# Moving row sums out of the first stage of a fused graph-attention layer and fetching column groups there

## What was changed

The first stage's four row sums go (`FIRST_SUMS`); two column groups of chunk 0 are fetched there instead, the two others behind the first two early tiles. Twelve tiles are now "early": one sum right behind the first stage's last row, four before the exponential of the level table, five more before the logarithm, one behind it and one in block 9 of the first chunk. The remaining four tiles are summed in blocks 13, 17, 26 and 29. VectorE takes two of three heads' clamps in three of four blocks also in the second chunk. One gate product of the second edge chunk moves behind the transpose of the logarithm.

```diff
-FIRST_SUMS = [8, 9, 10, 11]
-EARLY_TILES = [4, 5, 6, 7, 0, 1, 2, 3]
-SUMS_AT = {14: 4, 15: 9}
-SQUARE_LOADS = 3
+EARLY_TILES = [4, 5, 6, 7, 8, 9, 10, 11, 0, 1, 2, 3]
+LAST_EARLY_AT = 9
+SUMS_AT = {12: 13, 13: 17, 14: 26, 15: 29}
+SQUARE_LOADS = 2
+SQUARES_AHEAD = 2
...
-    if b < NB and b % 4 != 3:
+    if b < 2 * NB and b % 4 != 3:
         return HEADS - 1
...
+            def first_square(g):
+                sp.wait_ge(S["mask_mm_done"], RING + g + 1)
+                load_square(RING + g, g, slice(0, BANK))
...
                 if jb == SLOTS + RING - 1:
-                    for n, i in enumerate(FIRST_SUMS):
-                        sp.wait_ge(S["mask_mm_done"], RING + n + 1)
-                        load(RING + n, t["adj"][i * P:(i + 1) * P, :])
+                    for g in range(SQUARES_AHEAD):
+                        first_square(g)
...
-            for g in range(BPG):
-                sp.wait_ge(S["first_sum"], g + 1)
-                load_square(RING + g, g, slice(0, BANK))
             for n, i in enumerate(EARLY_TILES):
...
                 load(n % RING, t["adj"][i * P:(i + 1) * P, :])
+                if n + SQUARES_AHEAD < BPG:
+                    first_square(n + SQUARES_AHEAD)
...
-                for i in range(3 * RING, NB):
-                    sums_tile(i)
+                sums_tile(3 * RING)
+                sums_tile(3 * RING + 1)
                 sp.wait_ge(S["lse_ready"], 1)
...
+                sums_tile(3 * RING + 2)
                 for g in range(BPG):
                     square(1, g)
+                    if g == 2:
+                        sums_tile(3 * RING + 3)
...
-                if 0 <= jb - SLOTS - 1 < RING:
-                    n = jb - SLOTS - 1
-                    act.wait_ge(loads[RING + n], 32)
-                    need(act, S["first_sum"], n)
-                    column_sums(FIRST_SUMS[n], RING + n, first_out).then_inc(S["first_sum"], 1)
...
+            early_sums(0, 1)
             for c in range(EARLY, NC):
                 nc.scalar.activation(nsT[:, c * BANK:(c + 1) * BANK], ps[:, c, :], ACT.Copy).then_inc(S["ns_early"], 1)
...
-            early_sums(0, 2)
+            early_sums(1, 5)
...
-                early_sums(2, 4)
+                early_sums(5, 7)
                 edge_candidate(0)
                 edge_out(0, "Z")
-                early_sums(4, 8)
-                sums_tile(12)
+                early_sums(7, 10)
                 edge_out(1, "R")
                 log_exp(0)
...
-                sums_tile(13)
+                early_sums(10, 11)
...
+                    if b == LAST_EARLY_AT:
+                        early_sums(len(EARLY_TILES) - 1, len(EARLY_TILES))
...
-                edge_gates(1, "HIZ")
+                edge_gates(1, "HI")
                 turn_lse()
+                edge_gates(1, "Z")
```

More of the change, by code:

```diff
@@ L149 @@
 ROW_LOADS = row_load(NB - 1)
-FIRST_TILES = ROW_LOADS + 2
+FIRST_TILES = ROW_LOADS + len(EARLY_TILES) // RING
 def tile_head(a, p):
@@ L289, in build @@
         score_rows = at(8704, BANK)
-        first_out = g_i[:, :, :].rearrange("p k c -> p (k c)").bitcast(BF16)
         gat_x = at(9216, NB * per_block // TPC).rearrange("p (b h f) -> p b h f", b=NB, h=HEADS)
@@ L353, in build @@
             first_diag diag_ready ns_mm edge_mm edge_read edge_vec edge_cand
-            warm_ready xT_in0 xT_in1 xT_in2 xT_in3 x_first gat_in gat_mm gat_out first_sum early_sum count_ready
+            warm_ready xT_in0 xT_in1 xT_in2 xT_in3 x_first gat_in gat_mm gat_out early_sum count_ready
             level_split unsat_ready dens_ready den_mm log_step log_exp lse_mm lse_ready lse_stored lse_in0 lse_in1 diag_rows_in0 diag_rows_in1
@@ L463, in sums_tile @@
                 def sums_tile(i):
-                    sp.wait_ge(S["early_sum"], i - 2 * RING + 1)
+                    sp.wait_ge(S["early_sum"], i - RING + 1)
                     load(i % RING, t["adj"][i * P:(i + 1) * P, :])
@@ L784, in early_sums @@
                     column_sums(EARLY_TILES[n], n % RING, sum_out).then_inc(S["early_sum"], 1)
+            act.wait_ge(S["mask_mm_done"], NB)
+            nc.scalar.activation(score_rows, ps[:, ROW_BANK, :], ACT.Copy).then_inc(S["rows_out"], 1)
+            early_sums(0, 1)
+            for c in range(EARLY, NC):
+                nc.scalar.activation(nsT[:, c * BANK:(c + 1) * BANK], ps[:, c, :], ACT.Copy).then_inc(S["ns_early"], 1)
             act.wait_ge(S["neg_ready"], NB)
@@ L829, in sums_tile @@
                     if i == 3 * RING:
-                        act.wait_ge(S["early_sum"], 2 * RING)
+                        act.wait_ge(S["early_sum"], len(EARLY_TILES))
                     else:
@@ L1107, in general @@
                 first_rows_out()
-                early_sums(2, 8)
+                early_sums(5, len(EARLY_TILES))
                 act.wait_ge(S["gate_ready"], 1)
```

## The computation

```python
hp = (node_adj > 0) @ hW                       # node_adj: adj without its diagonal
e_plus = leaky_relu(concat([hp, hm]) @ a, 0.2)
att = softmax(where(edge_adj > 0, e_plus, NEG_INF), axis=1)
support += (att * edge_adj) @ hW               # three heads
edge_out = gru(node_adj @ h, h); node_out = gru(support / 3, h)
x = layernorm(x + de * edge_out + dn * node_out)
A = adj + eye                                  # second layer
rowsum = A.sum(axis=1)
A_norm = rowsum[:, None] ** -0.5 * A * rowsum[None, :] ** -0.5
x = layernorm(x + A_norm @ (x @ W.T + b))
```

## Baseline

| what | value |
| --- | --- |
| time of the profiled execution | 388.14 us |
| span of its trace | 386.2 us |
| TensorE busy | 366.3 us (95%) |
| ScalarE busy | 278.2 us (72%) |
| VectorE busy | 266.1 us (69%) |
| first stage, products of the row blocks | 19.5 to 70.3 us |
| level denominators on TensorE | 90.8 to 101.4 us |
| first exponential of the body | 119.9 us |
| chain of work that ended last | TensorE 49%, ScalarE 25%, VectorE 10%, DMA 3% |

### Profiler output for the unedited kernel

One profiled execution on the slowest core, in us unless ns is written; L12 is line 12 of the kernel. 1 busy time (PEld: TensorE's weight loads), 2 busy tenths in 40 slices (PEclk: granted clock), 3 DMA queues, 4 the chain that ended last, 5 costly groups with the idle time before them and its releaser, 6 DMA issues.

```text
span 386.2 us, 3574 instructions
## 1 busy us (share of the span) xinstructions
PE 366.3 (95%) x1172; PEld 168.2 (44%) x1172; DVE 266.1 (69%) x469; ACT 278.2 (72%) x338; POOL 25.6 (7%) x32
## 2 busy tenths in 40 slices
PE   7999979999978998999999899999999999999991
PEld 3543334444533433444444444444445444555460
DVE  0699819045247999976899989999794755474153
ACT  3697498258787999999999999999996650401134
POOL 1000000100000003100000500003100001001022
PEclk9999998999989999999999999999999999999997
DMA  8999999997674022241565533333002339563003
GB/s 259 374 417 421 422 421 384 402 406 300 277 305 159 0 109 110 109 149 61 199 217 217 204 124 109 109 136 111 0 0 109 121 143 395 205 224 112 0 27 88
DMA packets 24700, 76.61 MB, mean 198 GB/s; under 512 B 2993, under 2 KB 8802, under 8 KB 18530
## 3 DMA queue, kind: packets, MB, share of 16 engines
q1 hardware_dynamic: 23378, 75.68, 51.2%
q10 hardware_dynamic: 1296, 0.63, 0.6%
HBM read 75.22 MB, written 1.07 MB: 198 GB/s over the span
## 4 chain that ended last, share of the span: by engine, by line
PE 49%; ACT 25%; DVE 10%; issue 9%; DMA 3%; ACTq 1%; POOLq 0%; SPq 0%; POOL 0%; DVEq 0%
PE ps L2098 13%; ACT arena L851 11%; PE ps L2046 11%; PE ps L1901 10%; ACT arena L844 10%; DVE arena L1444 4%; PE ps L1957 4%; PE ps L1920 3%; DVE arena L1427 2%; DMA ring<-in_adjT 2%; ACT arena L762 2%; PE ps L1982 1%; PE ps L2061 1%; PE ps L2063 1%; DMA ring<-in_adj 1%
## 5 line engine op out<-in xcount | busy, mean ns | idle before, releaser
L2046 PE MATMUL ps<-arena 128*128 128x512 f32 x384 | 170.9, 595 | 5.0 <-DVE arena L1444 5.0
L1444 DVE TENSOR_TENSOR arena<-arena,ring 128x1536 f32<-128x1536 f32 x64 | 112.4, 1756 | 9.3 <-ACT arena L851 9.2
L2046 PEld LDWEIGHTS ps<-arena 128*128 128x128 f32 x384 | 71.6, 190 | 96.6 <-issue 80.2
L851 ACT ACTIVATE arena<-arena 128x1536 f32<-128x1536 f32 x64 | 94.8, 1480 | 6.5 <-DVE arena L1427 2.9
L844 ACT ACTIVATE arena<-arena,neg_depth 128x512 f32<-128x512 f32 x116 | 77.2, 708 | 9.1 <-PE ps L2046 9.1
L2098 PE MATMUL ps<-ring,supT 128*128 128x512 f32 (+1 forms) x160 | 58.1, 507 | 0.0
L1901 PE MATMUL ps<-ring,x_nat 128*128 128x512 f32 x96 | 44.8, 618 | 2.2 <-DVE ring L1186 2.2
L1427 DVE TENSOR_SCALAR arena<-arena,neg_depth 128x512 f32<-128x512 f32 x76 | 36.4, 493 | 11.2 <-PE ps L2046 11.2
L2098 PEld LDWEIGHTS ps<-ring,supT 128*128 128x128 f32 x160 | 29.9, 190 | 24.7 <-issue 23.4
L1188 DVE TENSOR_REDUCE low<-ring 128x1 f32<-128x2048 f32 x16 | 36.6, 2286 | 0.5
L766 ACT ACTIVATE arena<-ring 128x2048 fp8e4<-128x2048 f32 x16 | 29.8, 1902 | 4.0 <-DVE ring L1186 4.0
(11 more groups left out here) (158 smaller groups left out, 282.3 us busy)
## 6 DMA issues: line engine op xcount, KB each, us to landing
ring<-in_adjT SPq DMA_DIRECT2D x48, 1024.0 KB, 7.1
ring<-in_adj SPq DMA_DIRECT2D x16, 1024.0 KB, 9.6
arena<-lse_rows SPq DMA_DIRECT2D x4, 768.0 KB, 6.1
xT<-in_xT SPq DMA_DIRECT2D x4, 256.0 KB, 5.0
arena<-in_diag_row SPq DMA_DIRECT2D x4, 256.0 KB, 6.0
x_nat<-in_x SPq DMA_DIRECT2D x1, 768.0 KB, 14.1
out<-arena SPq DMA_DIRECT2D x3, 256.0 KB, 2.9
x_nat<-in_x SPq DMA_DIRECT2D x1, 256.0 KB, 8.0
```

Of the source, the lines that this page charges most:

```text
L851: nc.scalar.activation(weights[:, b % ESLOT, :, :], weights[:, b % ESLOT, :, :], ACT.Exp, scale=-1.0).then_inc(S["exp_block"], 1)
L1444: V.tensor_tensor(weights[:, e, :, :], weights[:, e, :, :], adj_block.unsqueeze(1).broadcast_to([P, HEADS, BANK]), ALU.mult).then_inc(S["w ...
L2046: last = mm(ps[:, acc_bank(c), :], gat_x[:, j, h, :], weights[:, j % ESLOT, h, :], start=j == 0 and h == 0, stop=j == NB - 1 and h == HEAD ...
```

## Timing with the edit

About level: a run takes 0.46% more time than it did.

The changed kernel takes 388.39 us (median of 20 runs, 387.39 to 389.92); the kernel before took 386.70 us in 20 runs beside it. The ratio is 1.0046, with a 95% interval of 1.0031 to 1.0061: slower by 0.5%, where 381 us was forecast. In a later set of runs the same two kernels had a ratio of 1.0023 (0.9998 to 1.0047), which no longer tells the loss from none. So the kernel does not gain; that it loses is shown by the first set alone.

A forecast was written before the change was run, and what follows sets the result against it. The prediction took saturated DMA engines to bound the first stage's late stretch, and ScalarE, VectorE and TensorE, all nearly full, the body. 386.8 - 6.7 (3.9 first stage, 2.8 logarithm) + 1 (coupling, delayed exponential) = 381 us, range 378.5 to 385.0.

The forecast's parts named there:

- the 6.7 us that the forecast counted up to the logarithm: First stage and logarithm together: 3.9 us from the late row block plus 2.8 us from the logarithm's wait.
- the row block for which TensorE waited 2.20 us: First stage, thirteenth row block: lands in time, saving the 2.2 us idle and 1.7 us of slower products, 3.9 us.
- The logarithm no longer waits: ScalarE's logarithm, held behind a row sum waiting for its tile, starts when its input is ready: 2.8 us gained.
- in time that ScalarE idled: Between first stage and logarithm: five sums of 2.1 us each come ahead of the exponential, in ScalarE's idle time.
- the coupling in the body: Body, all three engines near 47 of some 48 us: 1 us charged, including an exponential delayed by the fifth sum.
- room for the late block: First stage: nothing is issued between the seventh and ninth mask, and the late row block was expected in time.
- the delivery of the tenth tile: Ahead of the logarithm: DMA engines deliver tile ten at about 93 us, when ScalarE asks at 96.
- The forecast's own rival, 393 us: Sums stay bound by fetches, logarithm no earlier, three sums lengthen the second chunk by 6.3 us; any slowdown had 0.07.
- three sums and twelve clamps in the second chunk: Body's second chunk: sums take 6.3 us on ScalarE, clamps free it; net about -1 us there, +4.8 us on VectorE.

The follow-up runs named there:

- first pair: The first profiled traces of the kernel before and of the changed kernel; the changed kernel's profiled execution took 387.39 us.
- second pair of traces: Kernel before and changed kernel, both unedited, each traced again in the follow-ups: 387.55 us (profiled execution) before, 388.92 us (10 runs) changed.

## Review

### Why the prediction was wrong

**The main cause.** The forecast was 381 us; 388.39 us were measured, against 386.70 us before. The kernel does not gain because the exponential of the level table (0.7 us on ScalarE; its result feeds the level denominators, 192 products on TensorE) stands behind five row sums, four of which wait for their tiles. The first stage ends 3.8 us earlier, but ScalarE spends 6.75 us of the time behind it waiting for tiles and reaches the exponential at 85.98 us, 1.3 us later than before, though its input has by then been ready for 5 us. TensorE then idles 3.14 us ahead of the level denominators and runs them at a granted clock of 0.76 where it had been 1.00, 12.23 us instead of 10.54 us. This is shown by moving the exponential alone in front of two of those sums: on one chip the changed kernel then takes 383.78 us instead of 388.92 us, the gap is gone and the products take 10.54 us again. Against the kernel before it then takes 383.97 instead of 388.05 us on one chip and 383.78 instead of 387.55 us on another, and the logarithm of the softmax denominators starts at 100.94 and 101.02 us in its two traces, where before had 107.71 and 108.13 us. So the 6.7 us that the forecast counted up to the logarithm (3.9 us in the first stage, 2.8 us at the logarithm itself) were there to be had, and some 4 us of them reach the end; the order on ScalarE lost them.

**The first stage: right.** The forecast was that the row block for which TensorE waited 2.20 us lands in time and brings 2.2 + 1.7 = 3.9 us. The gap of 2.20 us and the slow twelve products are gone, and the stage ends 3.76 us earlier.

**The logarithm no longer waits: right, but worth little.** The forecast was 2.8 us, because ScalarE would no longer be at a sum when the input is there. It starts 0.03 us behind its input. But because the level denominators end later, the input is ready only at 106.00 us, where before it was ready at 104.87 us. So the logarithm is 1.68 us earlier, not 6.7 us.

**The step that failed** is the sentence that five sums stand ahead of the exponential "in time that ScalarE idled", and with it the term: 1 us for the coupling in the body and for an exponential delayed by the fifth sum together. ScalarE's time was free, the DMA engines' was not: behind the first stage they were asked for two column groups and five tiles where each 1 MB takes about 2.6 us (400 GB/s), and they were already saturated there before (share 1.04 between 60 and 90 us). The pause in the queue, in which the prediction saw only room for the late block, will have added to it, though that was not tried alone: between 45 and 50 us the engines moved 206 GB/s where before they moved 421. The prediction counted the delivery of the tenth tile, ahead of the logarithm, and that tile is there when ScalarE asks for it (its sum starts at 98.03 us without a wait); it did not count the fifth tile, ahead of the exponential, and that one lands at 84.07 us, when the exponential's input had been ready for over 3 us. The delay costs 5.1 us (the difference of the two medians on one chip), slower products included. The forecast's own rival, 393 us, had the sums stay bound by their transfers, which is what happened, but it looked for the loss at the logarithm and in the second chunk and not at the exponential.

**The body: nearly the right size, the mechanism not shown.** About 1 us was charged for three sums and twelve clamps in the second chunk, and for the delayed exponential; from its first weighting to the 49th the body alone takes 1.20 to 1.26 us longer in every trace of it (143.12 against 141.90 us in the first pair). With the clamps taken back and the three sums cut to 16 columns the kernel took 388.56 us, 1.0023 of the one before, and the body was still 1.05 us longer. So this load is not what cost the forecast gain, and it is not shown to be what the body costs either: that the charge fits is in part luck. Without that load and with it the body is 0.85 and 0.84 us behind at its 16th weighting, right after a sum that the change put into block 13 instead of block 4, still in the first chunk. In the traces the body turns a small gain into a small loss: the first weighting comes 1.05 us earlier than before and the first of the fourth chunk 0.17 us later.

**From the logarithm to the body** the lead shrinks from 1.68 to 1.05 us, and in a second pair of traces from 1.54 to 0.17 us. ScalarE waits 1.50 us for the gate product that the change put behind the transpose of the logarithm; before there was no such wait. That this wait is what costs the lead was read from the traces and not tried alone.

**Open.** The traces show an end 0.2 us (first pair) to 1.1 us (second pair) later than before: that is how far apart the last operations of VectorE stand (381.44 against 381.27 us and 382.00 against 380.92 us). In the first pair the stores of the result behind them were 0.8 us shorter after the change, so that the whole span came out 0.6 us shorter. The medians differ by 1.7 us in one set of runs and by 1.4 us in the other. Both traces of the kernel before are of executions with a granted clock (0.983, 0.984) below that of most of its runs, so that the first stage may gain less in a common execution than in the traced ones. No trace of a higher clock shows it.

### What to carry to other kernels

Work that is moved into an engine's idle time has to be counted against the transfers it needs, one by one, at every point where something on the critical path stands behind it in that engine's order: ScalarE, whose order is fixed by the program, passed a late tile on to whatever came next. A short operation that feeds a long one (here 0.7 us ahead of 10.5 us on TensorE) is best put in front of all work that can wait, and a gap ahead of matrix products can be dearer than its length, when the products behind it run at a lower clock (here 3.14 us of gap, then 1.69 us more). Follow the wanted gain milestone by milestone in both traces: that shows where it goes even when the end hardly moves.

### What the runs showed of the hardware

A store of 24 KB, issued 2.7 and 0.9 us behind two 1 MB loads of the same queue, took 4.7 and 6.7 us until the transfer that waits for it could be issued; 7.2 us behind the same loads it took 1.4 us (6.8 us behind them in a second trace: 1.9 us). ("DMA: Bandwidth & Descriptors" in the Trainium skill, section "Queues, rings and completion order", says that a DMA engine takes the descriptors of a ring in order; these numbers agree with it. No run here moved the loads behind the store.)

Chunk 2 of the body took 49.2 us behind the new second chunk and 48.55 us behind the old one, though its own instructions are the same. The difference repeats to 0.02 us in four traces; it grows in two steps of about 0.4 us, at the fourth weighting of the chunk and at the 15th, where VectorE waits 0.60 instead of 0.20 us for ScalarE. What carries it over from the chunk ahead was not found.
